# A GNN layer's DMA queue list: gathered pairs stored and edge rows fetched one edge step earlier, the last three blocks of rows fetched singly

## What was changed

SP's stores of pairs (`keep_pair`) stand one step or two earlier in its list, at 53/25 steps a pair in place of 11/5. Fetches of rows are made for groups: 23 pairs, then three single blocks. The first fetch stands after step 21 (before: 23), the second and third after step 23 (25), the fourth after step 24 (26), and from the fifth on 13/12 steps apart from step 24 (before: 10/9 from step 27). The last pair and single block of before became three single blocks, each fetched after the step that stores it. The scatters and their count are the same. With B = 49 and GR = 4, `LAST` is 24 before and 22 after.

```diff
--- before.py
+++ after.py
@@ -307,6 +307,15 @@
 
         NP = (B + 1) // 2
         NODE_PAIRS = NB // 2
+        ALONE = 3
+        groups = [(2 * p, 2) for p in range((B - ALONE) // 2)] + [(b, 1) for b in range(B - ALONE, B)]
+
+        def slot(i):
+            return (i + 1) % GR
+
+        def scattered_by(i):
+            return 16 * ET * sum(n for k, (_, n) in enumerate(groups[:i]) if slot(k) == slot(i))
+
         ECUT = PF // 16 * 16
         LCUT = LASTP // 16 * 16
 
@@ -468,34 +477,36 @@
             load_ends(2, 0, 1)
             load_attributes(2, 0)
             load_ends(3, 1, 1)
-            def fetch_rows(p):
-                g, n = (p + 1) % GR, min(2 * p + 2, B) - 2 * p
-                sp.wait_ge(rows_stored, 16 * (2 * p + n))
-                if p >= GR:
-                    sp.wait_ge(scattered[g], 16 * 2 * ET * (p // GR))
+            def fetch_rows(i):
+                b, n = groups[i]
+                g = slot(i) * XT
+                sp.wait_ge(rows_stored, 16 * (b + n))
+                if i >= GR:
+                    sp.wait_ge(scattered[slot(i)], scattered_by(i))
                 else:
-                    sp.wait_ge(ends_stored, 16 * (NP - 2 + min((p + 1) // 2, 2)))
-                sp.dma_start(G[:, g * XT:g * XT + n * ET, :],
-                             edge_rows[:, 2 * p * ET:(2 * p + n) * ET, :]).then_inc(rows_in[g], 16)
-
-            keep_at = {11 * (p - NODE_PAIRS) // 5: p for p in range(NODE_PAIRS, NP - 2)}
-            LAST = 11 * (NP - 2 - NODE_PAIRS) // 5
+                    sp.wait_ge(ends_stored, 16 * (NP - 2 + min((i + 1) // 2, 2)))
+                sp.dma_start(G[:, g:g + n * ET, :], edge_rows[:, b * ET:(b + n) * ET, :])\
+                  .then_inc(rows_in[slot(i)], 16)
+
+            keep_at = {53 * (p - NODE_PAIRS) // 25 - 1: p for p in range(NODE_PAIRS, NP - 2)}
+            LAST = 53 * (NP - 2 - NODE_PAIRS) // 25 - 1
             keep_at.update({LAST: NP - 2, LAST + 1: NP - 1})
             fetch_at = {LAST - 1: (0,), LAST + 1: (1, 2), LAST + 2: (3,)}
-            for p in range(GR, NP):
-                at = min(max(LAST + 3 + 10 * (p - GR) // 9, 2 * p + 4), B + 1)
-                fetch_at[at] = fetch_at.get(at, ()) + (p,)
+            for i in range(GR, len(groups)):
+                at = max(LAST + 2 + 13 * (i - GR) // 12, sum(groups[i]) + 1)
+                fetch_at[at] = fetch_at.get(at, ()) + (i,)
+            keep_pair(keep_at.pop(-1))
             for s in range(B - 5):
                 step(s, s % 2, (s + 4) // 2, full=s + 3 < FULL_EA, rows=s >= 2)
-                for p in fetch_at.get(s, ()):
-                    fetch_rows(p)
+                for i in fetch_at.get(s, ()):
+                    fetch_rows(i)
                 if s in keep_at:
                     keep_pair(keep_at[s])
             for s in range(B - 5, B + 2):
                 step(s, s % 2, (s + 4) // 2, x=s + 4 < B, ea=s + 3 < B, full=False,
                      targets=s < B, states=s < B)
-                for p in fetch_at.get(s, ()):
-                    fetch_rows(p)
+                for i in fetch_at.get(s, ()):
+                    fetch_rows(i)
 
 
         @block.gpsimd
@@ -536,21 +547,18 @@
             pool.wait_ge(tabled, 1)
             last_row = pool.to_reg(N - 1)
 
-            def pairs_size(p):
-                return min(2 * p + 2, B) - 2 * p
-
-            def scatter_rows(p):
-                g = (p + 1) % GR
-                pool.wait_ge(rows_in[g], 16 * (p // GR + 1))
-                for t in range(pairs_size(p) * ET):
-                    j = 2 * p * ET + t
+            def scatter_rows(i):
+                b, n = groups[i]
+                g = slot(i)
+                pool.wait_ge(rows_in[g], 16 * (i // GR + 1))
+                for t in range(n * ET):
                     pool.indirect_dma_start(
-                        out, bass.IndirectOffsetOnAxis(ap=scati[:, j:j + 1], axis=0),
+                        out, bass.IndirectOffsetOnAxis(ap=scati[:, b * ET + t:b * ET + t + 1], axis=0),
                         G[:, g * XT + t, :], None, bounds_check=last_row, oob_is_err=False)\
                         .then_inc(scattered[g], 16)
 
-            for p in range(NP - 3):
-                scatter_rows(p)
+            for i in range(len(groups) - ALONE - 1):
+                scatter_rows(i)
 
             pool.wait_ge(state_stored[0], 16 * (B // 2 + 1))
             pool.wait_ge(state_stored[1], 16 * (B // 2))
@@ -562,14 +570,15 @@
             pool.indirect_dma_start(xf[:, :], None, x,
                                     bass.IndirectOffsetOnAxis(ap=dstg[:, 0:1], axis=0))\
                 .then_inc(f_in, 16)
-            for p in range(NP - 3, NP):
-                scatter_rows(p)
+            for i in range(len(groups) - ALONE - 1, len(groups)):
+                scatter_rows(i)
             pool.wait_ge(f_row, 1)
             pool.indirect_dma_start(out, bass.IndirectOffsetOnAxis(ap=fixi[:, 1:2], axis=0),
                                     frow[:, 5, :], None, bounds_check=N - 1, oob_is_err=False)\
                 .then_inc(f_out, 16)
             for g in range(GR):
-                pool.wait_ge(scattered[g], 16 * ET * sum(pairs_size(p) for p in range((g - 1) % GR, NP, GR)))
+                pool.wait_ge(scattered[g], 16 * ET * sum(n for i, (_, n) in enumerate(groups)
+                                                         if slot(i) == g))
             pool.wait_ge(f_out, 16)
```

## The computation

```python
# x: 100000 x 64 nodes; src, dst: 50000 edges, dst sorted; edge_attr: 50000 x 32; H = 2 heads, C = 64
h = relu(layernorm(x))                       # per node
def layer(h):
    n = layernorm(h, ln1_g, ln1_b)
    q, k, v = n @ Wq + bq, n @ Wk + bk, n @ Wv + bv
    e = edge_attr @ We
    alpha = sum(q[dst] * (k[src] + e), per head) / sqrt(C)
    a = softmax of alpha over the edges of one dst
    agg = segment_sum(a * (v[src] + e), dst)
    o = agg @ Wp + bp + h
    return gelu(layernorm(o, ln2_g, ln2_b) @ W1 + b1) @ W2 + b2 + o
out = x + layer(h)
```

## The kernel as it stood

| | before |
|---|---|
| time, median of 3 (lowest to highest) | 1534.43 us (1532.86 to 1536.11) |
| the profiled execution's own time / its span | 1538.17 us / 1536.4 us |
| DVE busy | 1375.5 us, 90% |
| PE busy | 1195.8 us, 78% |
| POOL busy | 1143.2 us, 74% |
| ACT busy | 1110.1 us, 72% |
| scatters of GpSimd, line 547 | 392, 989 ns each; 133.8 us idle before them |
| gathers of GpSimd, lines 524 | 784, 959 and 957 ns each |
| granted clock of TensorE | 0.897 |
| stored X tile's like, DX<-in_x, 512 KB, issue to landing | 6.8 us |

### Its profile

How to read it: one execution, slowest core, us unless ns; L and a number is a source line. 1 busy time by engine, 2 the same in 40 slices (tenths; PEclk the granted TensorE clock), 3 DMA queues, 4 the chain that set the end, 5 groups by cost and what they waited for, 6 DMA issues and landing times.

```text
span 1536.4 us, 26759 instructions
## 1 busy us (share of the span) xinstructions
PE 1195.8 (78%) x6932; PEld 912.0 (59%) x6932; DVE 1375.5 (90%) x5323; ACT 1110.1 (72%) x2805; POOL 1143.2 (74%) x1189
## 2 busy tenths in 40 slices
PE   1688777777788888898888887888888888888840
PEld 1355444444455587777766766766767777767620
DVE  7999999999998679989899999999999999998840
ACT  2787777777777567777777787787787887777520
POOL 7777777777777777777767777747777777777775
PEclk9998999898999868988999999899898999998855
DMA  6365555555553434444344444444444434442420
GB/s 151 99 177 163 163 163 163 164 155 167 140 157 112 133 106 137 151 136 143 117 149 151 150 154 153 146 160 154 135 135 135 135 121 134 136 148 93 130 65 14
DMA packets 101540, 210.99 MB, mean 137 GB/s; under 512 B 28594, under 2 KB 40855, under 8 KB 95275
## 3 DMA queue, kind: packets, MB, share of 16 engines
q1 hardware_dynamic: 63632, 174.95, 35.4%
q0 software_dynamic: 37840, 35.32, 9.6%
HBM read 110.55 MB, written 103.51 MB: 139 GB/s over the span
## 4 chain that ended last, share of the span: by engine, by line
DVE 30%; POOL 24%; PE 20%; issue 13%; ACT 11%; SPq 1%; DMA 1%; DVEq 0%; POOLq 0%
POOL out L547 24%; ACT DO L826 7%; DVE rec L1309 3%; PE hid_ps L619 3%; PE k_ps L619 3%; DVE yst L1169 2%; PE v_ps L627 2%; PE tp L603 2%; DVE xst L1153 2%; DVE DO L1085 2%; DVE z L1217 2%; DVE raw L1224 2%; PE q_ps L627 2%; DVE hid L1286 2%; ACT L835 2%
## 5 line engine op out<-in xcount | busy, mean ns | idle before, releaser
L547 POOL DMA_INDIRECT out<-G,scati x392 | 387.8, 989 | 133.8 <-issue 119.2
L524 POOL DMA_INDIRECT G<-in_x,srci x392 | 375.9, 959 | 128.9 <-issue 118.6
L524 POOL DMA_INDIRECT G<-in_x,dstg x392 | 375.1, 957 | 119.5 <-issue 119.5
L826 ACT ACTIVATE DO<-DX,dnm 128x64 f32<-128x64 f32 x800 | 195.7, 334 | 0.0
L1085 DVE SCALAR_TENSOR_TENSOR DO<-DO,drs,bp_b 128x64 f32<-128x64 f32 x800 | 165.8, 282 | 0.0
L681 PEld LDWEIGHTS tp<-wq_s,DO 65*128 65x128 f32 x784 | 115.4, 219 | 70.7 <-ACT DO L871 43.9
L681 PE MATMUL tp<-wq_s,DO 65*128 65x128 f32 x784 | 125.6, 310 | 30.0 <-ACT DO L871 30.0
L1309 DVE TENSOR_TENSOR_SCAN rec<-factors,hid 128x128 f32<-128x128 f32 x392 | 129.2, 401 | 5.5
L929 ACT ACTIVATE DO<-tp 128x512 f32<-128x512 f32 x49 | 29.3, 597 | 132.7 <-PE tp L744 132.7
L603 PE MATMUL tp<-ident,aug_s 128*97 128x128 f32 x392 | 76.9, 326 | 61.6 <-DVE aug_s L1182 57.7
L603 PE MATMUL tp<-ident,z 128*128 128x128 f32 x400 | 70.0, 310 | 65.7 <-DVE z L1118 65.7
(11 more groups left out here) (277 smaller groups left out, 3175.4 us busy)
## 6 DMA issues: line engine op xcount, KB each, us to landing
states<-rec SPq DMA_DIRECT2D x49, 528.0 KB, 3.6
X<-ends SPq DMA_DIRECT2D x49, 512.0 KB
DX<-in_x SPq DMA_DIRECT2D x48, 512.0 KB, 6.8
ends<-G SPq DMA_DIRECT2D x24, 1024.0 KB
out<-OUTS SPq DMA_DIRECT2D x96, 256.0 KB
XD<-ends SPq DMA_DIRECT2D x49, 256.0 KB
edge_rows<-OUTE SPq DMA_DIRECT2D x49, 256.0 KB
G<-edge_rows SPq DMA_DIRECT2D x24, 512.0 KB, 5.0
```

The lines of the kernel that those rows point to most:

```text
L524: pool.indirect_dma_start(G[:, b % GR * XT + t, :], None, x, bass.IndirectOffsetOnAxis(ap=table[:, j:j + 1], axis=0))\
L547: pool.indirect_dma_start(out, bass.IndirectOffsetOnAxis(ap=scati[:, j:j + 1], axis=0), G[:, g * XT + t, :], None, bounds_check=last_row, ...
L826: ins = act.activation(DO[d % DR][:, t, :], DX[d % DR][:, t, :], ACT.Relu, bias=dnm[d % 2][:, t:t + 1])
```

## Forecast, written ahead of the run

GpSimd's chain ends the kernel, bounded by its gather's need for the last store of states: 14.1 us gained, less up to 8 us of edge-step slip, gives 6 us; part of the slip may be smaller. Forecast 1526.0 us, range 1520.0 to 1531.0.

## Measured

The kernel now needs 0.51% less time.

The changed kernel takes 1526.64 us (median of 11 runs, 1518.57 to 1531.91), the kernel before 1534.43 us (median of 11, 1525.24 to 1540.03). The ratio is 0.9949, 95% interval 0.9924 to 0.9974: faster by 0.5%, 7.8 us. The profiled execution took 1531.91 us, its span is 1530.2 us; of before it was 1538.17 and 1536.4 us. Both profiled executions are thus slower than their medians, and that of the changed kernel is the slowest of its eleven.

What follows compares the result with a forecast made beforehand.

Steps and rivals of the forecast that it cites:

- From the state gather to the end the list is unchanged, 64.5 us: End of GpSimd's list: from its gather of the states to the kernel's end takes 64.5 us, as before.
- GpSimd really waits twice in the edge stage, 17.1 us to win: GpSimd's edge stage: waits of 3.1 us for a store and 14.6 for the second row pair go, less 0.3 per issue.
- With the edge steps on time the last store of states is at 1453.6 us, and the end at 1522.3: Last store of states issued at 1453.55, landing some 4 us later; gather at 1457.8 plus 64.5 gives 1522.3.
- the 14.1 us of the sum: Span's end: the gain of 14.1 us if the edge steps stay on time, before any slip.
- The held fetches make the edge steps slip by up to 8 us: SP's fetch after step 35 waits 29 us for scatters, a step bears about 21: edge steps slip up to 8 us.
- The other side, edge steps at 20.5 us for all of these fetches and 1537 us: Held loads make edge steps follow GpSimd's 20.5 us pace, later steps too: slip 17 us, kernel about 1537 us; slower 0.03.

## Afterwards

### Why the prediction came out right, and which of its steps missed

The prediction was 1526.0 us, within 1520 to 1531; the measured time is 1526.64 us, a ratio of 0.9949 (0.9924 to 0.9974) to before.

**The main cause.** Before, GpSimd's chain of indirect DMAs had three waits: 4.6 and 3.1 us for stores of gathered pairs, and 14.6 us for the second pair of finished rows, which SP fetched one step late. The change takes all three away, and GpSimd could start its gather of the scan states 23.7 us sooner (1448.2 us of the span, before 1471.9). There it waits 18.2 us for the last store of states, which it did not before, so the end moves by 6.2 us in the profiled executions and by 7.8 us in the medians. Three variants show it. With the stores of pairs moved and the fetches left, the kernel took 1535.07 us, 0.9983 of before (0.9954 to 1.0011): GpSimd then waited 22.6 us for rows in place of 22.3 in all. With the gather of the states put one group of scatters later, the new wait was gone and the kernel took 1512.42 us, 0.9842 of before (0.979 to 0.9893). With the fifth and later fetches put back at their old steps the gain stayed (1521.62 us in one session, 1520.46 in another, 0.9898 and 0.993 of before), so it belongs to the first four fetches, and the one whose wait was long is the second. That the fetches alone would do it was not run, as the first ones need the stores.

**From the state gather to the end the list is unchanged, 64.5 us.** Held. It took 64.1 us in the changed kernel (1466.1 to 1530.2), 64.0 with the later fetches put back (1458.4 to 1522.4), 64.6 with the last blocks fetched as a pair and one (1454.7 to 1519.3).

**GpSimd really waits twice in the edge stage, 17.1 us to win.** Missed: it waited three times. The wait of 4.6 us at 778 us of the span, for the store of the pair that stood after step 11, was overlooked; 21.4 us were to be won. The end did not gain by it, because GpSimd waits for the states all the same, but its scatters began 8.0 us sooner than before (994.1 us, before 1002.1) where the prediction reckoned with 3.1 (999), and that shortened SP's waits for scatters in the step on the held fetches below.

**With the edge steps on time the last store of states is at 1453.6 us, and the end at 1522.3.** The mechanism was right, the number was one execution's. That store came at 1448.8 to 1460.2 us in the eight traces. In the changed kernel's first trace it came at 1460.2, 6.6 us later than in the trace before, and took 1.7 us longer to land than the prediction's 4.3; with a tail 0.4 us shorter, the 14.1 us of the sum became 6.2. The 6.6 us stood already at the end of step 24 (1019.4 us, before 1012.9), and why that step ended late is open. The changed kernel's second trace ends at 1522.2 us, where the sum without a slip had it. In medians: a span of 1522.3 us is a time of 1524.1, the measured 1526.64 is 2.6 above that, and the profiled execution before was 3.7 above its own median, so that 14.1 becomes 7.8.

One source of the variation is the granted clock of TensorE. Most steps have a mean of 0.81 to 1.00 and take 18.4 to 18.9 us; some have a mean of 0.68, that is, a good part at the lower of its two levels, 1.2 GHz in place of 2.4, and take 21.2. The Trainium skill, "TensorE: Matmul & The Clock Gate", section on the HAM clock gate, says that the gate's ratio is binary, which leaves these two levels; by that, a mean of 0.68 is an estimated 64% of the step at the lower one (1 - 0.64 / 2 = 0.68), which the trace does not contradict.

**The held fetches make the edge steps slip by up to 8 us.** The mechanism exists, but in the changed kernel's traces the slip was nothing, so this term of the sum was mis-sized. The prediction let SP wait 29 us after step 35, where a step bears 21. The longest of these waits was 17.1 us: the step before the fetch ended at 1225.8 us in place of 1218, and the scatters were done for a fetch at 1243.2 in place of 1247. SP's list fell behind, its stores of states of steps 35 and 36 standing 20.5 us apart, but VectorE went on at 18.5 us a step and read X 8.7 us after the load behind that fetch was issued, which is enough: where VectorE did wait for such a load, it had it some 5 us after the issue, where the prediction reckoned with 7. Neither VectorE nor ScalarE nor TensorE waited for a DMA in this stretch in either trace of the changed kernel. In two variants with the same fetches, one with the gather of the states a group later and one with the last blocks as a pair and one, the edge steps were earlier, VectorE waited three times for X, 4.4 and 4.8 us in all, and ten steps took about 5 us longer. What the held fetches cost in the median is not shown: with the later fetches at their old steps the kernel took 1520.46 us beside 1525.64 (0.993, 0.9896 to 0.9964, and 0.9954, 0.9923 to 0.9986 of before), 5.2 us less with overlapping intervals, but the variant with the pair and one, which has the held fetches, took no longer in its session (1521.56 us) than the later fetches put back in the same one (1521.62).

**That the number came out is thus partly luck.** The sum gave a gain of 6 us and the forecast put it at 8.4, on the ground that part of the slip might be smaller; 7.8 were measured. The 8 us of slip that the sum took off were not there in the traces; in their place stood executions in which the last store of states came later, or the kernel before was slower, than in the one trace that the sum was made from.

**The other side, edge steps at 20.5 us for all of these fetches and 1537 us.** It did not come. VectorE kept its 18.5 us beside the held fetches of the changed kernel and ran at 19.7 to 21.3 us for three steps in the two variants above. SP's list skips a step after the fetch at step 35, and there it caught up: its next stores of states in the changed kernel came after 17.2 us, then 18.6.

**The last three blocks one by one.** The prediction put no time on them. With them as a pair and one again the kernel took 1521.56 us, 0.9917 of before (0.9885 to 0.995), and GpSimd waited for no rows near the end.

### What to carry to other kernels

Taking a wait out of the chain that ends last is worth no more than the distance to the next thing that chain must wait for; read that distance from the same trace (here 14 us, where the waits summed to 21). A wait that heads an in-order list holds all that stands behind it, so a prefetch put too early ties the loads behind it to the engine that frees its buffer, and their consumer too once the slack is used up. Whether it is used up is read from the consumer's own timeline, not from the list's: here SP's instructions stood 20.5 us apart while VectorE's stood 18.5 apart. The Trainium skill, "Trainium Architecture — The Big Picture", section "What this means for kernel authors", has the engines independent unless a semaphore stands between them; here the traces agree, since VectorE kept its own pace beside a late SP, and came to wait for X (4.4 us in one trace, 4.8 in another) only through the semaphores of the loads that SP issued late. Last, before forecasting from a single trace, ask which of its times hang on something that varies: a new limit can be set by an event that moves by 10 us between executions.

### What the runs showed of the hardware that was not expected

- A step of the edge stage takes 18.6 us at a granted clock of 1.00 and 21.2 us at a mean of 0.68, though VectorE is busy for 17.9 and 18.0 us in the two: TensorE's busy time grows, from 14.7 to 19.7 us. The length does not fall evenly with the mean: a step at 0.81 took 18.4 us, and before the change one at 0.73 took 19.1. In one execution every fifth step was such a one; in another with the same instructions only two of the last 24 were.
- The spread of the times tells what the end hangs on. In one session, four runs of the kernel with its later fetches put back, whose end waits for the last store of states, spread over 10.2 us, and four runs of the one that ends through GpSimd alone over 2.1 us.
